# Attention on one core: the second PV group of a quarter issued right behind the first

### What is the reference?

```python
logits = einsum('bhqd,bhkd->bhqk', qh, kh) / sqrt(32)
logits = logits + log(tril * 1e-09 + 1e-09)      # tril: lower triangle, 1024 x 1024
attn = softmax(logits, axis=-1)
out = einsum('bhqk,bhkd->bhqd', attn, vh)
x = x + (out @ Wo + bo)
x = x + ffn(layernorm(x))
```

### What was edited?

In each quarter the second PV group, which was issued between `max_tile(3)` and `make_scoresT(..., 3)`, is issued directly behind the first one, ahead of `make_max_row` and of `make_scoresT(..., 2)`. Its increment of `s_pv` goes with it. Nothing else differs.

```diff
                         pv(v_par, last_p, 0)
+                        pv(v_par, last_p, 1).then_inc(s_pv, 1)
                         if p == 2 and not (last and t == NB - 1):
                             make_max_row(blk + 1, t + 1, not last or t + 2 < NB)
                         make_scoresT(blk, t, p, 2)
                         max_tile(2)
                         max_tile(3)
-                        pv(v_par, last_p, 1).then_inc(s_pv, 1)
                         make_scoresT(blk, t, p, 3)
                         max_tile(4)
                         max_tile(5)
```

### Where does the old version spend its time?

One profiled execution on the slowest core, in us unless ns is written; L12 is line 12 of the kernel. 1 busy time (PEld: TensorE's weight loads), 2 busy tenths in 40 slices (PEclk: granted clock), 3 DMA queues, 4 the chain that ended last, 5 costly groups with the idle time before them and its releaser, 6 DMA issues. The chain is left out here.

```text
span 4149.7 us, 62975 instructions
## 1 busy us (share of the span) xinstructions
PE 3647.3 (88%) x19143; PEld 1336.8 (32%) x19143; DVE 2902.4 (70%) x4161; ACT 1991.8 (48%) x2238; POOL 2143.9 (52%) x1454
## 2 busy tenths in 40 slices
PE   5979995989899998999999999988879997887785
PEld 3434441222222222222222222224434443333332
DVE  6766665767676676666767676647754445999999
ACT  4542222656556565655656565555645554222222
POOL 0000002767677676767767676777631111666666
PEclk8999996999999999999999999999989998988887
DMA  5754543121211212122121212218844445434442
GB/s 195 240 178 165 173 156 96 37 66 47 66 51 57 62 46 71 45 62 62 47 62 49 69 50 59 61 41 287 283 187 188 197 192 212 180 146 179 182 169 94
DMA packets 211454, 498.83 MB, mean 120 GB/s; under 512 B 25924, under 2 KB 84036, under 8 KB 184004
## 3 DMA queue, kind: packets, MB, share of 16 engines
q1 hardware_dynamic: 179048, 396.46, 29.1%
q10 hardware_dynamic: 32256, 100.67, 6.3%
HBM read 261.63 MB, written 184.55 MB: 108 GB/s over the span
## 5 line engine op out<-in xcount | busy, mean ns | idle before, releaser
L735 DVE TENSOR_REDUCE p_half_max<-p_scores 128x1 f32<-128x512 f32 x2040 | 1313.0, 686 | 600.1 <-PE p_scores L873 562.5
L687 POOL TENSOR_TENSOR p_pair_sum<-p_probT 128x512 f32<-128x512 f32 x1024 | 1289.3, 1272 | 616.1 <-ACT p_probT L841 603.9
L841 ACT ACTIVATE p_probT<-p_scoresT 128x1024 f32<-128x1024 f32 x1024 | 1033.6, 1025 | 800.0 <-PE p_scoresT L891 400.1
L891 PE MATMUL p_scoresT<-p_qs,p_ks 106*128 106x512 f16 x2048 | 678.1, 399 | 140.0 <-DMA p_qs<-p_lo 118.7
L873 PE MATMUL p_scores<-p_ks,p_qs 96*128 96x512 f16 x2048 | 704.9, 397 | 46.2 <-DMA p_qs<-p_lo 27.4
L900 PE MATMUL p_acc<-p_probT,p_v 128*32 128x512 f32 x4112 | 570.4, 628 | 0.2 <-ACT p_probT L841 0.2
L1404 POOL TENSOR_TENSOR p_lo<-p_h,p_hi 128x2048 f16<-128x2048 f32 x68 | 291.2, 4282 | 233.7 <-ACT p_hi L1468 233.7
L1340 PE MATMUL p_acc<-p_hi,all_win 128*128 128x512 f16 x1024 | 388.9, 380 | 12.0 <-POOL p_lo L1245 12.0
L1493 PE MATMUL p_acc<-all_wout,p_hi 128*128 128x512 f16 x1024 | 289.2, 409 | 115.9 <-POOL p_lo L1404 115.9
L1340 PE MATMUL p_acc<-p_lo,all_win 128*128 128x512 f16 x1024 | 388.9, 380 | 0.0
L891 PEld LDWEIGHTS p_scoresT<-p_qs,p_ks 106*128 106x128 f16 x2048 | 182.0, 100 | 632.7 <-ACT p_probT L841 330.3
(11 more groups left out here) (186 smaller groups left out, 4269.9 us busy)
## 6 DMA issues: line engine op xcount, KB each, us to landing
p_h<-h_s SPq DMA_DIRECT2D x68, 1024.0 KB, 12.0
h_s<-p_g SPq DMA_DIRECT2D x64, 1024.0 KB, 3.9
p_x<-x SPq DMA_DIRECT2D x35, 1024.0 KB, 7.8
p_ctx<-ctxT SPq DMA_DIRECT2D x33, 1024.0 KB, 5.3
p_oT<-oT_s SPq DMA_DIRECT2D x36, 512.0 KB, 4.5
p_raw<-xnT_s SPq DMA_DIRECT2D x17, 1024.0 KB, 6.5
p_raw<-kT_s SPq DMA_DIRECT2D x33, 512.0 KB, 4.3
p_raw<-qT_s SPq DMA_DIRECT2D x33, 512.0 KB, 5.2
```

Source lines behind the costliest of these rows:

```text
L687: pool.tensor_tensor(pair_sum[:, p % 2, j, :], probT[:, p % 2, j, 0, :], probT[:, p % 2, j, 1, :], ALU.add).then_inc(s_pre, 1)
L735: dve.tensor_reduce(half_max[:, slot, h * 4 + n // 2, n % 2:n % 2 + 1], scores[:, bank_of(t, p, n), :], axis=AX.X, op=ALU.max, negate=True ...
L841: act.activation(probT[:, p % 2, j, :, :], scoresT[:, j % 2, :, :], ACT.Exp).then_inc(s_exp, 1)
L891: last = pe.matmul(bank, ks[par][:, j, kt * P:(kt + 1) * P], qs[par][:, half, j, :], start=True, stop=not diagonal)
```

### What were the times without the change?

| | |
|---|---|
| time, median of 3 runs | 4151.69 us (4151.02 to 4153.42) |
| the profiled execution: time, span | 4151.6 us, 4149.7 us |
| PE (TensorE matmul) busy | 3647.3 us, 88% of the span |
| DVE (VectorE) busy | 2902.4 us, 70% |
| ACT (ScalarE) busy | 1991.8 us, 48% |
| POOL (GpSimd) busy | 2143.9 us, 52% |
| PE `p_acc<-p_probT,p_v` (PV), line 900 | 4112 instructions, 570.4 us |
| DVE `p_half_max<-p_scores`, line 735 | 2040 instructions, 1313.0 us, 686 ns each |
| stretch from 2000 to 2300 us, in attention | PE 275.30, DVE 204.59, ACT 176.96, POOL 214.03 us busy; granted clock 0.95 of full |

### What was expected?

TensorE, nearly always busy, was taken to bound attention, its score tiles also waiting for VectorE. Five quarters per half turn lose 2.35 us, times 32 = 75 us, less 20 for the clock: +55, 4207 us; range 4165 to 4250.

### Faster or slower?

The edit cost 1.9% of the run time.

The kernel took 4230.11 us, the median of 4 runs (4226.59 to 4232.05), against 4151.62 us (4 runs) for the kernel before on the same chip: a ratio of 1.0187, 95% interval 1.0170 to 1.0205, 78.5 us slower. The profiled execution took 4228.81 us with a span of 4226.8 us.

A forecast was written before the change was run, and what follows sets the result against it.

The forecast's parts named there:

- the main mechanism: Attention quarters: score tiles need VectorE's reduction two tiles earlier; moving the second PV group makes a regular quarter 0.55 us longer.
- the term for the clock: After the q and k waits: shorter waits should spare some dips of TensorE's clock; 20 us taken off.
- what the waits give back: Split q and k waits, 32: transfers start three quarters ahead, so most of those quarters' loss returns; five quarters' loss stays.
- The size of the quarter: Regular attention quarter: second piece 1.00 us longer less 0.1 for joined groups, third 2.15 instead of 2.49; 0.55 us longer.
- The third quarters of a block: Where the row of maxima holds the third tile up anyway: these quarters lose only some 0.2 us.
- The quarters in which VectorE also makes the normaliser: Quarters with the normaliser: VectorE's extra work adds some 0.3 us to the loss.
- the forecast's own sum ahead of that term: Per half turn, 3 x 0.55 + 2 x 0.2 + 0.3 = 2.35 us, times 32 = 75 us, before the clock's 20.

### Why was the prediction right, and which terms were off?

The forecast was 4207 us (4165 to 4250), slower; 4230.11 us was measured, 78.5 us more than before where 55 was forecast. The side and the main mechanism were right; the term for the clock failed, and what the waits give back was mis-sized.

**The main cause.** TensorE fills score tiles in two PSUM banks in turn, and a tile may be written only when VectorE has reduced the tile two places earlier. A quarter (256 keys) has eight tiles and two groups of PV products. Before the change the second PV group, 1.00 us, lay between tiles 3 and 4 and gave VectorE time. With both groups issued ahead of tile 2, VectorE idles 1.92 us and then has four reductions in a row, for which tiles 4 and 5 wait: taking the group out shortened the stretch from tile 2 to the sums by 0.41 us only (2.49 to 2.08), while putting it in front lengthened the stretch from the first PV group to tile 2 by 0.86. That is 0.45 us for a regular quarter (7.08 to 7.53). It was shown by halving the reductions: with them the old order takes 4124.8 us and the new one 4125.3, a regular quarter 6.81 and 6.73. And with the second PV group moved ahead of tile 2 but kept apart from the first, the kernel was slower still, 4261.9 us. The Trainium skill, "Perfetto Trace Analysis", section "Optimization Strategy", reads a gap that repeats on the engine that should be saturated as a possible lack of buffers; this trace agrees, with 236 waits of about 0.21 us in 2000 us, ahead of tiles that rotate through two banks. No run had more banks.

**The size of the quarter: forecast +0.55, measured +0.45.** The forecast took it that the stretch from tile 2 to the sums, without its PV group, becomes a copy of the stretch from the closing tiles (6 and 7) to the first PV group, 2.15 us; it became 2.08, and joining the groups saved 0.14 us rather than 0.1. The size came near, but the forecast read the two stretches as the same work, and they are not: both write four tiles, but the one from the closing tiles also makes two transposed pairs (the score products that ScalarE exponentiates), the other only one. Of the 0.66 us by which 2.49 less 1.00 falls short of 2.15, all was put down to VectorE. With halved reductions the stretch from the closing tiles still takes 1.88 us, so VectorE's part was 0.27 and most of the rest is the further pair. The copy holds all the same because in both stretches the reductions of two tiles hold up the next two, and the further pair mostly fits into that wait: with halved reductions the two stretches of the changed order are 0.33 us apart (1.88 and 1.55), with full ones 0.07 (2.15 and 2.08). That was luck. In quarters with the diagonal products (p = 3 of blocks 1 and 3, p = 0 and 1 of blocks 0 and 2) the loss was 0.33. There the transposed pair between tiles 3 and 4 takes 0.56 us instead of 0.44, and the stretch from tile 2 to the sums took 2.62 us before; after the change it is 2.08 as elsewhere, since the longer pair, too, fits into the wait. The kernel before, then after:

```profile
1958.20 0.59 PE L873 MATMUL p_scores<-p_ks,p_qs 96*128 96x512 f16 x2
...
1960.82 1.07 PE L906 MATMUL p_acc_sum<-p_pair_sum,p_ones 128*32 128x512 f32 x8
```

```profile
2193.70 0.59 PE L873 MATMUL p_scores<-p_ks,p_qs 96*128 96x512 f16 x2
...
2195.78 1.07 PE L906 MATMUL p_acc_sum<-p_pair_sum,p_ones 128*32 128x512 f32 x8
```

**The third quarters of a block, where the row of maxima holds up tile 3: forecast +0.2.** Measured +0.22 in blocks 1 and 3. Behind the wait in block 2 it was +0.58.

**The quarters in which VectorE also makes the normaliser: forecast +0.3 on top, measured nothing.** They take 7.53 us like the others. VectorE's extra steps hold up the last closing tile, by about 0.26 us, but that tile has slack: the next quarter's first tile waits as long in any case.

**The waits for the split q and k: forecast that each gives back the loss of three quarters.** Twice a turn, ahead of quarter p = 2 of blocks 0 and 2, TensorE waits for 24 transfers. They start only 4.33 us behind the sums of the last quarter of the block before (4.68 after the change), so that quarter's 0.33 us lies ahead of them and is lost. Behind that, the wait in block 2 gave back most of its two quarters: to its end it is 21.43 us before and 21.79 after, and the 0.36 are the later start of the transfers, as ScalarE's last exponential and with it GpSimd's low part come later. At block 0, around the start of the loop, three quarters take 29.21 us before and 29.26 after, but not as forecast. In the changed kernel TensorE stands still for some 3.2 us at the start of every turn with no wait shown (see the last part), before in 4 of the 14. The wait for q and k behind it is then absent or under 1.4 us in 13 of the 14 turns, and the first product that needs them comes on average 23.2 us behind the last sums instead of 21.9, where the transfers would let it start at 21.7. From there to the next sums it is 6.0 us instead of 7.3, nearly always at full clock. That the two balance was luck. That quarters right ahead of a wait are free was shown alone: with the change in just the two quarters ahead of each wait the kernel took 4151.0 us, ratio 1.0001.

**The step that failed: 20 us back from the clock.** The forecast took it that shorter waits would spare some dips of TensorE's clock. None was spared: each of the 14 turns between 785 and 2700 us has two stretches at a granted clock of 0.50, before and after. In block 2 the waits are still 4.4 us, and at block 0 the dip lies behind the standstill at the start of the turn where before it lay behind the wait in 10 of 14 turns:

```profile
2200.70 0.60 PE L891 MATMUL p_scoresT<-p_qs,p_ks 106*128 106x512 f16 x1 [3.31 <-issue]
```

```profile
2200.70:2204.70 4.00, 4.00 (x18) 1.45 (x22) 1.38 (x2) 2.67 (x3) 0.28 (x1) 0.50 0.24 55
```

In block 2, after a wait of 4.38 us the granted clock was 0.50 (the 1.2 GHz level) for 4 us and 0.67 in the next 4 (the windows of the kernel after, from there: us, busy of each engine, granted clock):

```profile
2011.90:2015.90 4.00, 4.00 (x14) 1.12 (x18) 1.47 (x3) 2.05 (x2) 1.77 (x2) 0.50 0.84 260
2015.90:2019.90 4.00, 3.96 (x19) 0.78 (x11) 1.17 (x4) 0.77 (x1) 0.77 (x1) 0.67 0.02 6
```

The stretch even got dearer, 8.54 us on average from the end of that wait to the sums instead of 7.96. Part of it is the +0.22 of any third quarter; the rest goes with the second PV group, which has moved forward into the slow part: the timeline of the kernel after shows 3.64 us for the 16 matmuls, against 1.86 at full clock.

```profile
2011.90 1.03 PE L891 MATMUL p_scoresT<-p_qs,p_ks 106*128 106x512 f16 x2 [4.38 <-DMA p_qs<-p_lo]
...
2014.56 3.64 PE L900 MATMUL p_acc<-p_probT,p_v 128*32 128x512 f32 x16
...
2021.95 0.60 PE L873 MATMUL p_scores<-p_ks,p_qs 96*128 96x512 f16 x2
```

Nothing should have been taken off for the clock: 75 us, the forecast's own sum ahead of that term, is close to the 78.5 measured. But it is close because errors cancel. Of the 4.70 us a turn in that sum, the regular quarters and the normaliser were 1.2 too dear; what the waits did not give back was 1.1 more than forecast, and the third quarters 0.2 more. Together that is the 4.79 measured.

### What carries over to other kernels?

Where one engine fills two banks and a second empties them, look where the first engine's other work stands: between the fills it gives the second time, while gathered in one place it leaves the second idle there and late behind it. Cut a loop body into pieces from start to start, and ask for each what would end it if its filler left. Another piece with the same waits can show the answer (here 2.15 us stood in the profile already and 2.08 came), but count the work in both first. Loss ahead of a wait whose end is set by a fixed chain was free here, but only from the point on at which that chain has started.

### What did the runs show of the hardware?

In the turns of attention of the kernels before and after, TensorE's granted clock was low behind each wait for q and k of 3.7 to 5.0 us (0.50 to 0.60 over the next 4 us). In the kernel with the second PV group ahead of tile 2 the waits in block 2 were 2.9 to 3.2 us, and most still had it, though often for less time: the mean granted clock from 785 to 2700 us was 0.97, against 0.95 in the kernels before and after. One wait there, of 3.00 us, left the clock at 1.00, as did waits of 0.62 us in the kernel before and 0.87 to 1.36 us in the changed one. The shorter waits of that kernel thus did spare some of the slow time; those of the changed kernel, 4.4 us in block 2, did not. Two windows with the low clock and the one without are:

```profile
1615.00:1619.00 4.00, 3.88 (x16) 0.88 (x17) 1.48 (x3) 1.94 (x2) 2.08 (x2) 0.63 0.79 254
...
1753.80:1757.80 4.00, 3.92 (x14) 0.94 (x14) 1.48 (x3) 2.05 (x2) 1.69 (x2) 0.50 0.80 259
```

```profile
1064.79:1068.79 4.00, 4.00 (x25) 1.02 (x25) 1.94 (x5) 2.74 (x3) 2.20 (x2) 1.00 0.81 260
```

The Trainium skill, "TensorE: Matmul & The Clock Gate", section "What's actually happening", says that the throttled state is the default one and that activity releases it; the rows agree in that the clock is low behind idle time and comes back while TensorE works (0.50, then 0.67 in the rows of the changed kernel above).

At the start of a turn TensorE sometimes stood still for 2.9 to 4.5 us with nothing to wait for in the profile ("issue"). This happened in 4 turns of the kernel before, but in 14 of the changed kernel. Each one goes with 9 more packets on the instruction queue, here of the kernel after:

```profile
q8 instruction: 148, 2.42, 0.2%
```

Before there were 58 packets and 4 such gaps; with halved reductions in the old order 76 and 6, with the change in four quarters only 67 and 5, in the changed kernel 148 and 14: always 22 + 9 for each gap. So it is likely that TensorE's code is loaded again there. The Trainium skill, "Advanced Engine Details and Errata", section "ISA Cache", states cache lines of 16 KB for instructions; the packets agree, 2.42 MB in 148 are 16.4 KB each. Why a mere change of order makes it happen in every turn was not tried. In the kernel before it cost nothing that can be seen, as the wait for q and k behind it is shorter by about as much: turns with the gap took 130.8 us, those without 131.6. With halved reductions in the old order turns with it took 130.1 us, those without 129.5.
